# Moving a transpose to another place in a tile's order of work, and second-layer products behind a small reduction

## What was changed

In the attention stage, beat 4, the query product moves behind the second-layer products of the same beat. In the tile stage `turn_e` of a tile moves from between the two halves of its own identity product to the step before, between the linear attention product and `turn_back`; `copy_e` moves with it to the end of ScalarE's step. Tile 0 has both ahead of the loop. `fills` follows, so the banks' turns are those of the new order.

```diff
@@ attention stage, TensorE, beat
                 elif k == 4:
                     key_top(s + 2)
-                    query(s + 2, 1)
                 elif k in (5, 6):
                     query(s + 2, k - 3)
                 if k < 8:
                     layer2(s - 2, k // 2, k % 2)
+                if k == 4:
+                    query(s + 2, 1)
@@ tile stage, fills
-            yield "pb", "x", 0, 2
+            yield from (("pb", "x", 0, 2), ("pb", "e", 0, 2))
...
-                    yield from (("pa", "a", s, 2), ("pb", "e", s, 2), ("pv", "kv", s, 1))
+                    yield from (("pa", "a", s, 2), ("pv", "kv", s, 1))
...
                     yield "pv", "b", s, 3
+                if s + 1 < TILES:
+                    yield "pb", "e", s + 1, 2
@@ tile stage, TensorE
             turn_x(0)
+            turn_e(0)
...
                     identity(s, 0)
-                    turn_e(s)
                     identity(s, 1)
...
                     linear_attention(s)
+                if s + 1 < TILES:
+                    turn_e(s + 1)
                 if cur:
                     turn_back(s)
@@ tile stage, ScalarE
             high_x(0)
+            copy_e(0)
...
                     quantized_inner(s - 2)
-                if cur:
-                    copy_e(s)
...
                     high_x(s + 1)
+                    copy_e(s + 1)
```

## The program it belongs to

```python
# layer 0: attention over channels, keys reduced to 128 landmarks, 16 heads
q = conv1(x, to_q_w, to_q_b);  k = conv1(source, to_k_w, to_k_b)
k = v = einsum('bdm,mk->bdk', k, proj_k)
prob = softmax(einsum('bdhn,bdhk->bhnk', qh, kh) / DH ** 0.5)
msg = conv1(einsum('bhnk,bdhk->bdhn', prob, vh).reshape(b, D, N), merge_w, merge_b)
h = relu(batchnorm(conv1(concatenate([x, msg]), mlp_w1, mlp_b1)))
x = x + tanh(g_xattn[0]) * conv1(h, mlp_w2, mlp_b2)        # second layer of the MLP
# from here on the tile stage
x = x + tanh(g_ffn[0]) * einsum('bsd,ed->bse', layernorm(x), identity)
qh = softmax(layernorm(x) by heads, over d);  kh = softmax(ctx by heads, over n)
x = x + tanh(g_xattn[1]) * einsum('bnhd,bhde->bnhe', qh, einsum('bnhd,bnhe->bhde', kh, vh))
x = x + tanh(g_ffn[1]) * quantized_swiglu(layernorm(x))    # int8-like gate, up, down
```

## Baseline

| what | value |
| --- | --- |
| time, median of 3 runs | 1320.13 us (1318.49 to 1321.69) |
| the profiled execution: its own time / its span | 1318.84 us / 1317.0 us |
| busy over the span: PE, DVE, ACT, POOL | 1107.9, 800.9, 564.9, 250.8 us |
| mean granted clock of TensorE | 0.937 |
| 230 to 530 us (attention stage): PE, DVE busy; granted clock | 288.04, 179.07 us of 300.00; 0.99 |
| 830 to 1085.6 us (tile stage): PE, DVE busy; granted clock | 236.17, 194.88 us of 255.60; 1.00 |

### One profiled run, no edit

The page is one execution under the profiler, slowest core; times in us unless marked ns, Lnnn a source line. Parts: engine busy times, 40 slices in busy tenths (PEclk is TensorE's granted clock), DMA queues, the critical chain, the costliest instruction groups (busy, mean ns, idle before and its releaser), DMA issues. The chain is left out here.

```text
span 1317.0 us, 15524 instructions
## 1 busy us (share of the span) xinstructions
PE 1107.9 (84%) x5598; PEld 567.8 (43%) x5598; DVE 800.9 (61%) x1508; ACT 564.9 (43%) x814; POOL 250.8 (19%) x201
## 2 busy tenths in 40 slices
PE   3476568999989999989896956999999999999965
PEld 3143233544435454433232434555555555555532
DVE  5576766675745647273403326777777777777762
ACT  0112545455544545546551314554544444444442
POOL 3001021210202011021201001232222222323321
PEclk8696889999989999989997978999999999999988
DMA  6443755745383534454433351112111111221000
GB/s 190 128 142 100 247 173 182 216 161 168 105 242 121 172 107 131 130 147 168 135 109 92 112 169 64 49 64 74 71 65 64 65 65 65 81 80 65 32 17 32
DMA packets 77403, 151.51 MB, mean 115 GB/s; under 512 B 28752, under 2 KB 33488, under 8 KB 76304
## 3 DMA queue, kind: packets, MB, share of 16 engines
q1 hardware_dynamic: 59360, 95.71, 23.0%
q10 hardware_dynamic: 12096, 33.58, 7.4%
q0 software_dynamic: 5872, 21.24, 5.1%
HBM read 106.45 MB, written 44.04 MB: 114 GB/s over the span
## 5 line engine op out<-in xcount | busy, mean ns | idle before, releaser
L935 DVE TENSOR_REDUCE NMAX<-pm 128x4 f32<-128x512 f32 x256 | 164.2, 683 | 181.2 <-PE pm L369 180.7
L670 ACT ACTIVATE PT<-ps,SCALE 128x512 f32<-128x512 f32 x256 | 161.1, 681 | 110.5 <-PE ps L369 110.3
L1293 PE MATMUL t_pa<-IT,t_XT 128*128 128x512 f16 x768 | 173.7, 383 | 11.4 <-DVE t_XB L1673 9.9
L369 PE MATMUL pw<-MSG,W1M 128*128 128x512 f32 x256 | 131.8, 640 | 25.2 <-DVE MSG L957 25.2
L369 PE MATMUL pw<-H,W2T 128*128 128x512 f32 x256 | 119.9, 599 | 3.4 <-ACT H L689 3.3
L369 PE MATMUL pm<-WU,IT 128*128 128x256 f16 x512 | 86.6, 290 | 40.3 <-DMA IT<-q_parts 23.5
L1293 PEld LDWEIGHTS t_pa<-IT,t_XT 128*128 128x128 f16 x768 | 74.7, 99 | 100.3 <-issue 16.8
L1546 POOL TENSOR_TENSOR t_RSTD<-t_VE,t_MHALF 128x1 f32<-128x1 f32 x48 | 33.8, 704 | 342.2 <-DVE t_VE L1591 342.2
L369 PE MATMUL ps<-IT,KE 128*128 128x512 f16 x256 | 79.7, 389 | 20.3 <-DMA KE<-k_parts 12.9
L369 PE MATMUL pw<-XW,W1P 128*128 128x512 f16 x384 | 95.2, 385 | 0.3
L689 ACT ACTIVATE H<-pw,HBIAS,HSCALE 128x512 f32<-128x512 f32 x64 | 49.8, 778 | 103.9 <-PE pw L369 103.9
(11 more groups left out here) (225 smaller groups left out, 1773.2 us busy)
## 6 DMA issues: line engine op xcount, KB each, us to landing
head_messages<-MU SPq DMA_DIRECT2D x64, 256.0 KB, 3.1
WG<-in_ctx_t ACTq DMA_DIRECT2D x8, 1024.0 KB, 5.0
WD<-in_x ACTq DMA_DIRECT2D x8, 1024.0 KB, 6.4
q_parts<-WD SPq DMA_DIRECT2D x32, 256.0 KB, 2.7
IT<-q_parts SPq DMA_DIRECT2D x64, 128.0 KB, 2.9
XR<-in_x ACTq DMA_DIRECT2D x8, 1024.0 KB, 7.2
MSG<-head_messages SPq DMA_DIRECT2D x16, 512.0 KB
x<-XR ACTq DMA_DIRECT2D x16, 512.0 KB, 3.5
```

The lines of the kernel that those rows point to most:

```text
L369: return nc.tensor.matmul(dst, l, r, start=first, stop=last, **kw)
L670: nc.scalar.activation(PT[:, g % 2, 2 * j + e, :], ps[e][:], ACT.Exp, scale=SCALE[:, b % 3:b % 3 + 1]).then_inc(ps_read[e], 1)
L935: nc.vector.tensor_reduce(NMAX[:, t:t + 2, 2 * p:2 * p + 2], pm[i][:].rearrange("p (t e k) -> p t e k", t=2, k=LAND), AX_X, ALU.max, negat ...
L1293: return nc.tensor.matmul(dst, l, r, start=first, stop=last, **kw)
```

## Expected

TensorE was taken to set the pace, with VectorE capping the gain in the tiles: 1320.1 - 4.2 (tile stage) - 5.4 (attention stage) = 1310.5 us. The range, 8 times in 10, was 1305.0 to 1316.5 us.

## Measured

Change in run time: -1.0%.

| what | before | after |
| --- | --- | --- |
| time, median | 1319.58 us (1318.49 to 1321.69, 4 runs) | 1306.50 us (1303.94 to 1308.12, 4 runs) |
| ratio after / before, 95% interval | | 0.9895 [0.9868, 0.9922] |
| profiled execution: its own time / its span | 1318.84 / 1317.0 us | 1307.84 / 1306.0 us |
| PE, DVE, ACT busy over the span | 1107.9, 800.9, 564.9 us | 1110.0, 799.0, 565.8 us |
| one tile in the steady part of the tile stage | 31.27 us | 30.87 us |

The kernel is faster by 13.1 us of the medians and by 11.0 us of the two profiled executions. The work is the same, so the time came out of waits. "One tile" is the distance from one tile's first addition behind the turning back (t_XB, VectorE) to the next tile's.

What follows compares the result with a forecast made beforehand.

Steps and rivals of the forecast that it cites:

- The transposes are free at the new place: Tile stage, ahead of the turning back: the moved transposes' 0.87 us fit TensorE's 0.96 us idle time, costing nothing.
- VectorE caps what the identity product wins: Tile stage, after the identity product: VectorE comes 0.28 us earlier; the other 0.6 us becomes waiting ahead of the gate product.
- The tile stage's 4.2 us: Tile stage: VectorE comes earlier by 0.28 us in each of 15 tiles, 4.2 us in all.
- The attention stage's 5.4 us: Attention stage: four 1.8 us waits for the keys' maximum go, one gain is swallowed; three steps count, 5.4 us.
- The forecast's way to the other side: Tile stage: transposes miss the gap, delaying the turning back 0.87 us a tile, 1323.6 us; slower by over 0.2%: 0.06.

## Review

### Why the prediction was right, and which term was too small

The change made the kernel 13.1 us faster (1319.58 to 1306.50 us); 9.6 us were forecast, 5.4 in the attention stage and 4.2 in the tile stage. The main cause is that two pieces of TensorE's time were put into gaps in which TensorE waited anyway: eight transposes a tile (0.87 us) and a second-layer product in four attention steps (1.8 us of waiting each). With either part alone the kernel was faster by 7.8 us (tile part) and 6.8 us (attention part), and the ratios multiply to that of the whole, 0.9890 against 0.9895.

**The transposes are free at the new place: right.** TensorE's gap ahead of the turning back (the transposes of the weighed attention result) was 0.96 us and the moved transposes need 0.87. With six of the eight left out there the tile stayed at 30.87 us; with each done twice it grew to 31.47 us, by 0.60 us, so some 0.27 us of room are left (0.87 - 0.60).

**VectorE caps what the identity product wins: right.** The forecast was that VectorE, which had waited only 0.28 us for the identity product, comes earlier by no more than that, and that the other 0.6 us turn into a longer wait of TensorE ahead of the gate product, which needs VectorE's scaling of the down product. Of the 0.87 us only 0.40 us a tile came out (31.27 to 30.87 us), and that wait grew by 0.48 us, from 0.19 to 0.67 us. At the old place, leaving out 0.65 us of transposes gave the same 0.40 us, and adding 0.87 us cost 0.86 us. With 1.22 us of VectorE's work put behind the scaling in both kernels, the move of the transposes was worth 0.88 us a tile (30.92 to 30.04 us), all of their length.

**The tile stage's 4.2 us: mis-sized.** The sum was 15 tiles x 0.28 us. It was too small twice. First, 0.28 us was the idle time in the record, and the tile gained 0.40 us. VectorE's back-to-back records overlap by 0.08 us (one ends at 1088.85 us, the next begins at 1088.77), so a wait that goes gives back its idle time and that overlap, 0.36 us; from the addition behind the turning back (t_XB) to the addition behind the identity product's second half (t_XA) the tile is in fact 0.37 us shorter (12.33 to 11.96 us). On TensorE the overlap is 0.16 us, and gaps of 0.67 and 0.19 us gave back 0.83 and 0.35 us. The Trainium skill (Perfetto Trace Analysis, section Summary: the profiler window per engine type) says that VectorE's window runs to the write's acknowledgement and leaves out the prefetch ahead of it, while TensorE's end is estimated; the trace agrees so far as records of work without a wait overlap by those 0.08 and 0.16 us.

Second, the cap holds only where VectorE's run is full with the work of the tiles around. In the second tile it has no earlier tile's quantized inner product to do, and before the change it waited 0.95 us for the identity product there, not 0.28. In the last tile it has no next tile's maximum and statistics to do, and it waited 1.34 us for the down product, where in the steady tiles it does not wait. Both in the kernel before:

```profile
817.05 0.75 DVE L1644 SCALAR_TENSOR_TENSOR t_XA<-t_pa,t_GID,t_XA 128x512 f32<-128x512 f32 x1 [0.95 <-PE t_pa L1293]
...
1258.99 0.75 DVE L1743 SCALAR_TENSOR_TENSOR t_YD<-t_pw,t_SC,t_SWD 128x512 f32<-128x512 f32 x1 [1.34 <-PE t_pw L1293]
```

With the tile part alone, the way from the first tile's t_XB to the second's went from 30.62 to 29.74 us and the last one from 30.03 to 29.16 us, which is the 0.87 us in full; with six transposes left out at the old place they went to 29.96 and 29.38 us, the 0.65 us in full. So the stage gave 13 x 0.40 = 5.2 us and 0.88 + 0.87 us at the edges. The first tile, from its split of the normed input (t_XT) to its t_XB, scatters with TensorE's clock: 31.43 to 32.13 us in three traces with the old order (the first half of its identity product took 6.86 to 8.12 us there, against 5.34 us at full clock in the steady tiles) and 30.40 to 30.93 us in three with the new one, 0.5 to 1.7 us less. That makes 7.5 to 8.7 us where 4.2 were counted. In the profiled execution of the whole change some 2.4 us of it went to a gate product at the lower clock (below).

**The attention stage's 5.4 us: right in its mechanism, its size open.** The forecast was that four waits of 1.8 us for the keys' maximum go and that one of the four comes back as a longer wait for the scaled messages. All four went, and that wait grew from 4.45 to 6.6 us in the profiled executions before and after, and by 1.78 us in the mean of five traces each. By the time of the kernel with this part alone it is worth 6.8 us, within an interval of 4.4 to 9.3 us; by the traces, from the first step's messages to the last step's, 4.7 us in that pair of executions and 3.5 us in the medians of five each. One piece that the forecast left out shows in the pair: in the step that swallows its gain, TensorE's lead is 1.75 us at the end of the longer wait (369.36 to 367.61 us) and 1.15 us a few products later (375.07 to 373.92 us), because more of the work behind the wait ran at half clock. The mean granted clock was 0.59 from 369.30 to 374.80 us before the change and 0.54 from 367.60 to 373.70 us after it, and the same six matmuls took 1.87 us before and 2.47 us after:

```profile
372.93 1.87 PE L369 MATMUL pw<-XW,W1P 128*128 128x512 f16 x6
```

```profile
371.19 2.47 PE L369 MATMUL pw<-XW,W1P 128*128 128x512 f16 x6
```

Why the messages did not come earlier was not said in the prediction: the inverse sums that their scaling needs took 7.1 us to land instead of 1.5 because a DMA of 2 KB in 4-byte pieces was under way. With that DMA held back to a later beat the sums landed in 1.5 us, but the load of the queries came late instead, with 4.6 us of waiting; the kernel gained nothing.

So the tile term was about half of what came, and by the traces (not by the time of that part alone) the attention term was 0.7 to 1.9 us too large. If the traces are right, the two errors run opposite ways, and that the total came out nearer than the tile term is in part luck.

**The forecast's way to the other side did not come about.** It was that the transposes do not fit and cost up to 0.87 us a tile; the eight cost nothing there.

### What to carry to other kernels

Where two engines take turns at being last, price a removed piece of work by the smaller of its length and the other engine's idle time ahead of the place where they meet, plus the overlap that back-to-back records of that engine show; then look for the tiles at the edges of the stage, where the other engine has less to do and the whole piece can count. A piece of work on the chain of waits is free where a shorter version leaves the next start unchanged, so try the same piece cut and doubled at both places: the price is often not the same upwards and downwards. After such a move look for work of the engine that is now last and can go behind the meeting point: here a VectorE reduction of 1.22 us, put behind the down product's scaling, gave another 0.83 us a tile (30.87 to 30.04 us) after the move's 0.40 us. Read a gain of a few microseconds in a stage that waits for DMA from several traces: of the attention stage here, five traces with the same order of work lay up to 6 us apart.

### What the runs showed of the hardware

A small DMA can hold up a larger one of another engine. 2 KB of weight maxima, written in 4-byte pieces from GpSimd, took 10.2 us to land, and a 64 KB store from SyncE at that time 7.1 us instead of 1.5. The Trainium skill (DMA: Bandwidth & Descriptors, section Issuing engines are not separate DMA queues) says that DMAs of all issuing engines run on the same DMA engines; the trace agrees, in that the delay went (1.5 us again) when the small one was held back.

The granted clock after the same idle time is not always the same. Ahead of the second tile's gate product (16 matmuls of the quantized gate) TensorE was idle for 3.26 us in every trace, before the transposes of the quantized input. In the kernel before, the gate product then ran at full clock; in the profiled execution of the changed kernel at half, 1.2 GHz. The timeline of each, and the stretches of before and after (us, PE, PEld, DVE, ACT and POOL busy, granted clock, DMA share, GB/s):

```profile
822.96 3.62 PE L1293 MATMUL t_pw<-WG,t_QT 128*128 128x512 f16 x16
```

```profile
822.00:827.00 5.00, 4.21 (x25) 2.07 (x26) 1.67 (x7) 4.81 (x7) 0.55 (x1) 1.00 0.00 0
```

```profile
815.62 5.97 PE L1296 MATMUL t_pw<-WG,t_QT 128*128 128x512 f16 x16
```

```profile
814.00:820.00 6.00, 5.21 (x19) 2.46 (x20) 1.58 (x6) 5.10 (x7) 0.55 (x1) 0.50 0.00 0
```

This product took 3.62 us in the traces of either part alone, and 5.3 to 6.1 us in all six traces of kernels that hold the whole change. Of the kernel before with other edits it took 3.62 us with two transposes a tile and with the small exchange held back, 4.8 us with the context's maximum moved and 5.3 us with sixteen transposes. So it does not go with one part of the change; what decides it was not found.

VectorE's rounding of the quantized inner product stands in its run with 2.03 us (2.01 to 2.03 us in the first 15 tiles). In the last tile, where GpSimd does nothing beside it, the same instruction takes 0.49 us:

```profile
1091.90 2.03 DVE L1734 TENSOR_SCALAR t_XI<-t_XI,t_RSC 128x512 f32<-128x512 f32 x1
...
1302.43 0.49 DVE L1734 TENSOR_SCALAR t_XI<-t_XI,t_RSC 128x512 f32<-128x512 f32 x1
```

In the steady tiles a product on GpSimd is under way from 1091.50 to 1093.64 us, and the rounding ends at 1093.93. The Trainium skill (Perfetto Trace Analysis, section Optimizing Scalar/DVE Operations) says that the two engines share a read port, which some VectorE operations hold as an exclusive lock. That fits, since 0.49 us ahead of the rounding's end (1093.44 us) the product on GpSimd was nearly over; no run here separates it from another cause.
